# Routing of a top-1 mixture of experts: max_index, a rank by accumulated products, the last rows behind it, and unread products on TensorE

**Trace summary.** One profiled execution on the slowest core, in us unless ns is written; L12 is line 12 of the kernel. 1 busy time (PEld: TensorE's weight loads), 2 busy tenths in 40 slices (PEclk: granted clock), 3 DMA queues, 4 the chain that ended last, 5 costly groups with the idle time before them and its releaser, 6 DMA issues.

```text
span 207.8 us, 3816 instructions
## 1 busy us (share of the span) xinstructions
PE 171.1 (82%) x824; PEld 121.1 (58%) x825; DVE 164.4 (79%) x606; ACT 113.1 (54%) x294; POOL 139.9 (67%) x144
## 2 busy tenths in 40 slices
PE   0329698899898989531698899999999999999991
PEld 0215265757666638421365577777777777777770
DVE  2789899999999676794898998878787878795641
ACT  4689679998997770450143344444444444444430
POOL 1287889999999922004777777777777777654335
PEclk9999999879996969655589999999999999999999
DMA  6588356395989976580344333323333234211010
GB/s 161 186 303 303 114 192 198 123 371 172 341 288 268 304 201 205 152 267 26 104 106 115 120 93 114 103 88 105 95 100 103 84 88 104 110 46 53 34 57 0
DMA packets 20732, 31.16 MB, mean 150 GB/s; under 512 B 2559, under 2 KB 14343, under 8 KB 20713
## 3 DMA queue, kind: packets, MB, share of 16 engines
q1 hardware_dynamic: 16520, 21.24, 32.2%
q0 software_dynamic: 3744, 9.47, 15.1%
q10 hardware_dynamic: 448, 0.23, 0.4%
HBM read 22.41 MB, written 9.44 MB: 153 GB/s over the span
## 4 chain that ended last, share of the span: by engine, by line
PE 59%; DVE 24%; issue 6%; ACT 4%; DMA 3%; POOL 1%; SPq 1%; DVEq 0%; POOLq 0%; ACTq 0%
PE bank L818 20%; PE bank L838 14%; PE bank L715 5%; DVE sv L922 4%; PE bank L716 4%; PE bank L794 4%; PE bank L829 4%; DVE sk L922 3%; DVE six L902 3%; PE bank L727 3%; PE bank L685 3%; ACT shared L558 2%; DMA shared<-x 2%; DVE six L1078 1%; PE bank L705 1%
## 5 line engine op out<-in xcount | busy, mean ns | idle before, releaser
L465 POOL DMA_INDIRECT shared<-x_rows,get_id x39 | 37.8, 970 | 27.9 <-DVE get_id L1058 16.3
L818 PE MATMUL bank<-wgu,ngt 128*128 x156 | 54.4, 472 | 0.0
L471 POOL DMA_INDIRECT out<-ob,put_id x39 | 39.2, 1006 | 21.5 <-DVE ob L1154 12.9
L838 PE MATMUL bank<-wdn,hht 88*128 x156 | 40.0, 379 | 0.0
L640 ACT ACTIVATE sg<-bank,rstd 128x176 f32<-128x176 f32 x39 | 15.9, 407 | 37.0 <-PE bank L818 30.6
L818 PEld LDWEIGHTS bank<-wgu,ngt 128*128 128x128 f32 x156 | 27.4, 195 | 9.3 <-issue 1.1
L631 ACT ACTIVATE ngt<-bank 128x256 f32<-128x256 f32 x39 | 15.0, 384 | 26.5 <-PE bank L794 26.0
L838 PEld LDWEIGHTS bank<-wdn,hht 88*128 88x128 f32 x156 | 26.6, 190 | 2.2
L1138 DVE SCALAR_TENSOR_TENSOR hh<-bank,rstd,sg 128x176 f32<-128x176 f32 x39 | 15.5, 397 | 15.0 <-ACT sg L640 14.9
L794 PE MATMUL bank<-kc,ng 128*128 128x128 f32 x78 | 15.9, 286 | 7.9 <-DVE ng L1123 7.9
L409 POOL TENSOR_TENSOR x2t<-yt,shared 128x512 f32<-128x512 f32 x14 | 17.6, 1275 | 6.3 <-DVE yt L932 6.1
(11 more groups left out here) (103 smaller groups left out, 300.9 us busy)
## 6 DMA issues: line engine op xcount, KB each, us to landing
x_rows<-row SPq DMA_DIRECT2D x8, 528.0 KB, 5.3
shared<-ctx_t SPq DMA_DIRECT2D x8, 512.0 KB, 5.4
shared<-x_t SPq DMA_DIRECT2D x8, 512.0 KB, 4.6
shared<-x SPq DMA_DIRECT2D x7, 512.0 KB, 3.8
wgu<-gate_up_t SPq DMA_DIRECT2D x8, 352.0 KB, 5.4
wdn<-down_t SPq DMA_DIRECT2D x8, 176.0 KB
shared<-x_rows,get_id POOLq DMA_INDIRECT x39, 2.8
out<-ob,put_id POOLq DMA_INDIRECT x39, 2.4
```

The costliest lines, as they stand in the source:

```text
L465: pool.indirect_dma_start(out=xg[:, n, :], out_offset=None, in_=scratch, in_offset=bass.IndirectOffsetOnAxis(ap=get_id[:, n:n + 1], axis=0 ...
L471: pool.indirect_dma_start(out=out, out_offset=bass.IndirectOffsetOnAxis(ap=put_id[:, n:n + 1], axis=0), in_=ob[n % 4][:, :], in_offset=Non ...
L818: last = nc.tensor.matmul(gu_ps[k % 2][:, 0:2 * I], ngt[k][:, g, :], wgu_flat[:, g, bass.ds(at, 2 * I)], start=(g == 0), stop=(g == G - 1))
L838: last = nc.tensor.matmul(o_ps[k % 2][:, 0:C], hht[k][:, a, :], wdn_flat[:, a, bass.ds(at, C)], start=(a == 0), stop=(a == 1))
```

**Old kernel.**

| what | us |
|---|---|
| median of the runs | 209.03 |
| the profiled execution, its own time | 209.81 |
| its span in the trace | 207.8 |
| first and last work of FINAL's logits, rank and table | 79 to 97 |
| first gather starts | 95.94 |
| the first tile's transposes start | 100.06 |
| TensorE's mean granted clock, share of full speed, 80 to 84 us | 1.00 |
| the same, 84 to 88 us | 0.59 |
| the same, 88 to 104 us | 0.50 |
| the same, 104 to 108 us | 0.85 |
| the same, 108 us to the end | 1.00 |
| TensorE busy, 116 to 130 us | 13.85 of 14.00 |

**Reference program.**

```python
x = x + _L0_xattn_ref(64, 64, 256, w, u, _layernorm(x), ctx_2048)     # a scan over each sequence
h = _layernorm(x).reshape(-1, 256)
logits = jnp.einsum('th,eh->te', h, router_w)                         # 8 experts
top_vals, top_idx = jax.lax.top_k(logits, 2)
weight = jax.nn.softmax(top_vals, axis=-1)[:, 0]
expert = top_idx[:, 0]
act = silu(einsum('th,eih->eti', h, gate_w)) * einsum('th,eih->eti', h, up_w)   # I = 176
out_e = einsum('eti,ehi->eth', act, down_w)
x = x + out_e[expert of the token] * weight
```

**Modification.**

`keep_logits` and `first_best` are replaced for the last two blocks by `pick`, which takes the expert's number from `max_index`. FINAL's logits are computed by channel halves. The totals are accumulated by TensorE in PSUM: a product with ones for each tile adds that tile's counts to all later tiles and to a 33rd column, and the scan and the addition on VectorE are gone. The rows of LATE and FINAL stand behind the ranks in TensorE's order. Products that nobody reads (`turn_over`) are issued in three places: 20 before the table's products, 20 once the table is ready, 12 once the first gather has landed.

```diff
         cand = sb("cand", [P, NT, E])
         first = sb("first", [P, NT])
         hot = sb("hot", [P, E, NT], BF16)
+        place = sb("place", [P, 2 * JT, 8], mybir.dt.uint32)
         order_b = sb("order_b", [P, P], BF16)
         one_b = sb("one_b", [P, P], BF16)
         iota_b = sb("iota_b", [P, P], BF16)
         tile_b = sb("tile_b", [P, NT, 2], BF16)
-        same_e = sb("same_e", [P, E, NT])
         ones8 = sb("ones8", [P, E])
-        upto = sb("upto", [P, E, NT])
         based = sb("based", [P, E, NT])
         slot3 = sb("slot3", [P, E, NT])
         part_nt = sb("part_nt", [P, E])
...
         kt_ps, num_ps = bank[0:2], bank[4:6]
         decay_ps = (bank[3], bank[6])
         rwt_ps = bank[7][:, 0:G * E].rearrange("p (g e) -> p g e", e=E)
-        rank_ps = bank[0][:, 0:E * NT].rearrange("p (e i) -> p e i", e=E)
-        tot_ps = bank[1][:, 0:E * NT]
+        rank_ps = bank[1][:, 0:E * (NT + 1)].rearrange("p (e i) -> p e i", e=E)
         id_ps = bank[2][:, 0:2 * WIDE]
         ngt_ps, gu_ps, hht_ps, o_ps = bank[0:2], bank[2:4], bank[4:6], bank[6:8]
 
...
+        last_half_ready = sem("last_half_ready")
...
-            nc.gpsimd.memset(same_e[:, :, 1:NT], 1.0)
-            nc.gpsimd.memset(same_e[:, :, 0:1], 0.0)
...
                 i, h = t
                 pi, ph = back(t, 1, 2)
                 wait(pe, x2t_ready[h], 2 * i + 2)
-                if t == FINAL:
-                    wait(pe, eb_ready[h], 2 * i + 1)
-                else:
-                    wait(pe, logit_read[ph], pi + 1)
+                wait(pe, logit_read[ph], pi + 1)
                 for j in range(JT):
                     for g in range(G):
                         last = nc.tensor.matmul(logits_of(t)[:, j, :], x2t[h][:, g, j * P:(j + 1) * P], rwt[:, g, :],
                                                 start=(g == 0), stop=(g == G - 1))
+                last.then_inc(logit_ready[h], 1)
+
+            def last_logits():
+
+                i, h = FINAL
+                wait(pe, eb_ready[h], 2 * i + 1)
+                for g in range(G):
+                    if g == 0:
+                        wait(pe, x2t_ready[h], 2 * i + 1)
+                    else:
+                        pe.wait_ge(last_half_ready, 1)
+                    for j in range(JT):
+                        last = nc.tensor.matmul(logits_of(FINAL)[:, j, :], x2t[h][:, g, j * P:(j + 1) * P], rwt[:, g, :],
+                                                start=(g == 0 and j == 0), stop=(g == G - 1 and j == JT - 1))
                 last.then_inc(logit_ready[h], 1)
 
             def rows(t, q):
...
                         last = nc.tensor.transpose(kt_ps[g][:, j * P:(j + 1) * P], xn[h][:, j, g * P:(g + 1) * P], ident)
                     last.then_inc(kt_ready[h], 1)
 
+            def rank(a, b, count):
+
+                pe.wait_ge(hot_ready, count)
+                for n in range(a, b):
+                    nc.tensor.matmul(rank_ps[:, :, n:NT + 1], one_b[:, :],
+                                     hot[:, :, n:n + 1].to_broadcast([P, E, NT + 1 - n]), start=(n == 0), stop=False)
+                return nc.tensor.matmul(rank_ps[:, :, a:b], order_b[:, :], hot[:, :, a:b], start=False, stop=(b == NT))
+
             def step(t, s):
                 if active(s, 2):
                     read_out(back(t, 2, 2))
...
             run_blocks(step, 3, BLOCKS + 1)
             read_out(FINAL)
             logits(LATE)
-            logits(FINAL)
+            last_logits()
+
+            pe.wait_ge(eb_ready[FINAL[1]], BLOCKS)
+            rank(0, NT - 2 * JT, 1)
+            rank(NT - 2 * JT, NT - JT, 2)
+            rank(NT - JT, NT, 3).then_inc(rank_ready, 1)
             rows(LATE, 0)
             rows(LATE, 1)
-
-            pe.wait_ge(hot_ready, 3)
-            nc.tensor.matmul(bank[0][:, 0:E * NT], order_b[:, :], hot[:, :, :].rearrange("p e i -> p (e i)"), start=True, stop=True)
-            nc.tensor.matmul(tot_ps, one_b[:, :], hot[:, :, :].rearrange("p e i -> p (e i)"),
-                             start=True, stop=True).then_inc(rank_ready, 1)
             rows(FINAL, 0)
             rows(FINAL, 1)
+
+            def turn_over(count):
+                for n in range(count):
+                    nc.tensor.matmul(bank[5][:, 0:E * NT], one_b[:, :], hot[:, :, :].rearrange("p e i -> p (e i)"),
+                                     start=True, stop=True)
+
+            turn_over(20)
             pe.wait_ge(num_hi_ready, 2)
             for c, (a, b) in enumerate(LO_PARTS):
                 pe.wait_ge(at_lo_ready, c + 1)
...
             last.then_inc(id_ready, 1)
 
 
+            pe.wait_ge(table_ready, 1)
+            turn_over(20)
             pe.wait_ge(word_ready, 1)
             pe.wait_ge(wgu_in, 16 * E)
             pe.wait_ge(wdn_in, 16 * E)
...
                 if live(s, -1):
                     down(back(t, 1, 4), down_at[0])
 
+            pe.wait_ge(xg_in[0], 16)
+            turn_over(12)
             transpose_x((0, 0))
             transpose_x((0, 1))
             gate_up((0, 0), pe.snap(expert[0] * (2 * I)))
...
                 wait(dve, rows_ready[h], 2 * i)
                 wait(dve, logit_ready[h], i)
                 wait(dve, y_ready[h], 2 * i + G)
-                vec.tensor_tensor(x2t[h][:, 1, :], yt[h][:, 1, :], xt[h][:, 1, :], ALU.add).then_inc(x2t_ready[h], 1)
+                vec.tensor_tensor(x2t[h][:, 1, :], yt[h][:, 1, :], xt[h][:, 1, :], ALU.add)\
+                    .then_inc(last_half_ready if t == FINAL else x2t_ready[h], 1)
 
             def keep_logits(t):
 
...
                 link(vec.tensor_reduce(first[:, a:b], cand[:, a:b, :], AX.X, ALU.min))
                 vec.tensor_tensor(hot[:, :, a:b], kc[:, K_E8:K_E8 + E].unsqueeze(2).to_broadcast([P, E, b - a]),
                                   first[:, a:b].unsqueeze(1).to_broadcast([P, E, b - a]), ALU.is_equal).then_inc(hot_ready, 1)
+
+            def pick(t, at, a):
+
+                i, h = t
+                wait(dve, rows_out[h], 16 * i)
+                wait(dve, logit_ready[h], i + 1)
+                for j in range(JT):
+                    last = vec.max(row[h][:, j, TOP:TOP + 8], logits_of(t)[:, j, :])
+                link(last)
+                for j in range(JT):
+                    last = vec.max_index(place[:, at + j, :], row[h][:, j, TOP:TOP + 8], logits_of(t)[:, j, :])
+                last.then_inc(logit_read[h], 1)
+                dve.wait_ge(logit_read[h], i + 1)
+                vec.tensor_tensor(hot[:, :, a:a + JT], kc[:, K_IOTA:K_IOTA + E].unsqueeze(2).to_broadcast([P, E, JT]),
+                                  place[:, at:at + JT, 0].unsqueeze(1).to_broadcast([P, E, JT]), ALU.is_equal)\
+                    .then_inc(hot_ready, 1)
 
             def step(t, s):
                 before = back(t, 1, 2)
...
             first_best(0, NT - 2 * JT)
             divide(FINAL)
             add_half(FINAL)
-            keep_logits(LATE)
-            dve.wait_ge(logit_read[0], BLOCKS // 2)
-            first_best(NT - 2 * JT, NT - JT)
-            keep_logits(FINAL)
-            dve.wait_ge(logit_read[1], BLOCKS // 2)
-            first_best(NT - JT, NT)
+            pick(LATE, 0, NT - 2 * JT)
+            pick(FINAL, JT, NT - JT)
             dve.wait_ge(rank_ready, 1)
             dve.wait_ge(hot_ready, 3)
 
-            link(vec.tensor_tensor_scan(upto[:, :, :].rearrange("p e i -> p (e i)"), same_e[:, :, :].rearrange("p e i -> p (e i)"),
-                                        tot_ps, 0.0, ALU.mult, ALU.add))
-
-            link(vec.tensor_scalar(part_nt[:, :], upto[:, :, NT - 1], HALF, 1.0 / P, ALU.add, ALU.mult))
+            link(vec.tensor_scalar(part_nt[:, :], rank_ps[:, :, NT], HALF, 1.0 / P, ALU.add, ALU.mult))
             link(vec.tensor_scalar(nt_f[:, :], part_nt[:, :], ROUNDER, ROUNDER, ALU.add, ALU.subtract))
             link(vec.tensor_tensor_scan(end_f[:, :], ones8[:, :], nt_f[:, :], 0.0, ALU.mult, ALU.add))
             link(vec.tensor_sub(base[:, :], end_f[:, :], nt_f[:, :]))
-            link(vec.tensor_tensor(slot3[:, :, :], upto[:, :, :], rank_ps, ALU.add))
             link(vec.scalar_tensor_tensor(out=based[:, :, :], in0=base[:, :].unsqueeze(2).to_broadcast([P, E, NT]),
-                                          scalar=float(P), in1=slot3[:, :, :], op0=ALU.mult, op1=ALU.add))
+                                          scalar=float(P), in1=rank_ps[:, :, 0:NT], op0=ALU.mult, op1=ALU.add))
             link(vec.tensor_tensor(slot3[:, :, :], based[:, :, :], hot[:, :, :], ALU.mult))
             link(vec.reduce_sum(slot[:, :], slot3[:, :, :].rearrange("p e i -> p i e"), AX.X))
 
```

**Effect.** The kernel now needs 1.0% more time.

The changed kernel took 210.98 us (median of 5 runs, 210.19 to 211.25) against 209.03 us before (5 runs): a ratio of 1.0103 with a 95% interval of 1.0066 to 1.014, so it is slower, by 2.0 us. Forecast were 209.5 us and a range up to 210.7.

What follows compares the result with a forecast made beforehand. The start of the first gather, which waits for the table and the stores of rows, was taken to set the time: 209.0 + 0.6 (later gather) - 0.1 (clock full sooner) = 209.5 us, range 207.9 to 210.7.

Steps and rivals of the forecast that it cites:

- The mechanism: First gather's wait: the table comes sooner, but the stores of rows land later and end last, so its gain is lost.
- the gather starts 0.6 us later: First gather of rows: stores shift by 2.4 us, rows land at about 95.8, gather starts at about 96.5.
- The rank's products need about 2.1 us at full clock: TensorE after FINAL's logits: some 4,700 columns, from 82.96 to about 85.3 us, ending as the rank did before.
- The rows land when the last data has gone: Stores of rows before the change: last data gone at about 93.4 us, 1.6 us before the table at 95.0.
- Behind LATE's store 2.18 MB are left: Store queue: two experts' weights and FINAL's store follow LATE's, 2.18 MB, which took 8 us from the first byte.
- The table comes at 93.3 instead of 95.0: Table ahead of the gather: scan (0.69) and addition (0.42) go, pick saves about 0.5, TensorE is faster under its products.
- Unread products delay the first tile, hidden behind VectorE, and give 0.1 to 0.3 us back: Tile stage: transposes delayed by up to 1.5 us, hidden by VectorE's chain; full clock sooner gives 0.1 to 0.3 us.

**Why the prediction was wrong in its size.**

The main cause of the slowdown is that the first gather of rows now waits for the stores of rows and no longer for the table. The transposes of the last block but one (LATE) were put behind the ranks, so its store is issued 5.5 us after the logits instead of 1.7 us. Behind it in the same queue stand 1.06 MB of expert weights and the store of the last block (FINAL). In the changed kernel the last store landed 3.15 us after the table was ready; before, the table was the later of the two. From the first gather to the end all eight traces take 111.2 to 112.2 us, so the kernel's time follows the gather's start. Three measurements show the cause. With LATE's transposes alone put back ahead of the ranks the changed kernel took 208.89 us, level with the 208.7 us of the kernel before beside it (ratio 1.0007, 0.9982 to 1.0032); its gather starts 14.3 us after the logits, against 13.0 before the change and 16.0 with all of it, and faster output products, told below, make up for the 1.3 us. With that one move alone made in the old kernel it took 211.81 us (ratio 1.0153, 1.0098 to 1.0209). With the weights issued ahead of LATE's store, and the transposes left behind the ranks, the changed kernel took 206.78 us (ratio 0.992, 0.9881 to 0.996).

- **The mechanism: right.** The prediction said that the table's gain would be lost to the stores, that they would end last, and that the direction was slower.
- **Its size, "the gather starts 0.6 us later": the step that failed.** Measured inside the traces from a point that both kernels share, the start of the last block's output products, the gather starts 23.3 us after it in the changed kernel (73.02 to 96.34) and 21.8 us before the change (74.14 to 95.94): 1.5 us later, not 0.6. The medians say 2.0 us (1.4 to 2.9 by the interval). Counted from the end of the logits, where the prediction's sum begins, the gather is 3.0 us later, 2.4 more than forecast: two terms of the sum, below, were too small by 1.6 and 0.6 us, and some 0.2 us is spread over the rest.
- **"The rank's products need about 2.1 us at full clock": mis-sized, 3.7 us.** They ran from the logits' end at 80.34 to 84.07. The 24 first ones have 4,128 columns and took 3.29 us, 0.80 ns a column; the rate at half clock had been 0.91 ns a column (32 products of 80 columns in 2.34 us). The clock was at full until some 0.4 us after the logits, then at half (0.59 as the mean of 80 to 84 us), although the products followed each other without a gap. The prediction took the full clock of the stretch before for granted. These 1.6 us fell on both waits: on the stores, and on the table.
- **"The rows land when the last data has gone": a missing term of about 0.6 us.** The last data moved at about 94.8 us and the gather was released at 95.49 us. With the move alone made in the old kernel it was 94.1 and 94.70 us. So the slack of the stores in the kernel before was, by this estimate, about 1.0 us (data until 93.4, 0.6 us to the landing, table at 95.0), not 1.6. In its page "DMA: Bandwidth & Descriptors", section "Anatomy of one DMA", the Trainium skill says for transfers issued by GpSimd that the semaphore can't be updated before the last byte is confirmed as landed; these stores, issued by SyncE, show a delay of that kind.
- **"Behind LATE's store 2.18 MB are left": misread, without effect.** The 2.18 MB are all that moved in that stretch, LATE's own store included; behind it stand 1.6 MB. The time of the whole, 8 us from the first byte, was what the sum used, and it held: some 8 us again in the changed kernel, from about 86.7 to 94.8 us.
- **"The table comes at 93.3 instead of 95.0": wrong, and it did not matter.** Counted from the logits' end, the table was ready after 12.0 us in both kernels (82.96 to 95.02; 80.34 to 92.34). The scan (0.69 us) and the addition (0.42 us) did go, and max_index saved 0.26 us (1.71 us from the logits to the last one-hot, then 1.45), not 0.5: each of its four pairs of instructions took about 0.14 us. From the ranks' end to the table it took 8.3 us instead of 9.7, but the ranks ended 3.7 us after the logits instead of 2.4, and that gave all of it back. The last one-hot was ready at 81.79 us, so what max_index saved did not count: the ranks were still at work.
- **"Unread products delay the first tile, hidden behind VectorE, and give 0.1 to 0.3 us back": right in that they hardly count.** From the first gather to the end it took 111.9 us before and 111.8 after, and without them the changed kernel took 210.96 us, no different. The forecast gain is too small for these runs to show. Their effect on the clock was small as well: without them it was still at 0.93 from 88 to 92 us, and 0.50 from 92 to 96 us, where with them it was 1.00.
- **A gain that the prediction did not see.** The last block's output products took 3.4 us instead of 5.1 us, since the clock was at full there. That hides part of the loss, and the sum came nearer to the measured time by this luck: from the logits' end the gather is 3.0 us later (12.98, then 16.00 us), and 1.5 us of it is back ahead of that point. The gain is as large as what the half clock cost the ranks: before, the clock was at half from 74.5 to 77.9 us, under the output products, and in the changed kernel from 80.7 to 84.1 us, under the ranks. That the one stretch took the place of the other is not shown. The products took 3.4 us in all five profiles of kernels with the changed code, and 5.1 us in all three profiles with the old code, though that stretch of code is the same in both. The only difference in the instructions ahead of it, two fills of a small tile at the start, is not it: they stand in one of the five as well. Why the clock falls there in one and not in the other is not settled.

How much of the slowdown is due to the position of the transposes and how much to the longer ranks ahead of them is split by the traces only. With the old, short ranks ahead of the transposes LATE's store came 4.8 us (old kernel) and 4.6 us (changed kernel) after the logits, with the long ones 5.5 us, with the old order 1.7 us. So about four fifths of the store's delay is the position. The gather started 15.0 and 14.9 us after the logits with the short ranks, 16.0 with the long ones and 13.0 before, so of its 3.0 us about 2 are the position and 1 the ranks. The timed runs of the changed kernel with the old counts (median 210.94 us, 208.53 to 212.1) are too scattered to confirm it. Nor is it settled why the move alone cost 3.1 us in the old kernel where its trace shows a gather later by 2.0 us; that trace is from its lowest run, and 2.0 us is the lower end of the interval.

**What to carry to other kernels.**

Before work is moved out of the way of a critical chain, list every wait of the step that both feed, with the slack of each in the trace: here the second wait had about 1 us of slack and the move cost it over 3 us. A store that is issued late also holds back what stands behind it in its queue; loads that nobody needs yet but that stand between two stores are better issued before the first. Here that was worth 4.2 us of the median against the changed kernel, of which the gather's earlier start is 3.5 us and a clock that stayed at full behind it about 0.6 us. In the old kernel it was not tried. When TensorE's products are costed in a stretch to which new work is moved, give the sum at half clock too.

**What the runs showed of the hardware.**

TensorE's granted clock fell to half inside an unbroken run of products. In the changed kernel and the three others with its ranks it fell 0.3 to 0.5 us after the end of the last two blocks' logits products (8 columns each, 32 of them in the trace, over 3.9 us), while other products followed at once; in the changed kernel it was at full again at about 84.1 us. In the kernel before, it fell 1.8 us after the end of the same products, with the engine idle for 0.8 us just ahead of that, and stayed at half until about 105 us. In its page "TensorE: Matmul & The Clock Gate", section "The HAM clock gate", the Trainium skill ties the half clock to an idle engine and the full clock (2.4 GHz) to a busy one; here the engine was busy for 4.00 of 4.00 us by the profile (80 to 84 us) at a mean clock of 0.59, so busy time as the profile counts it did not hold the clock.

The queue's order decided when the last store landed. In its page "DMA: Bandwidth & Descriptors", section "Queues, rings and completion order", the Trainium skill says that each engine takes the descriptors of a ring in order. The runs agree: with 1.06 MB of weights ahead of it the last store's data was through 5.9 us after its issue (88.87 to about 94.8); with the weights moved ahead of both stores it was through 2.7 us after its issue (88.60 to about 91.3). The order also delayed the issue itself: the four loads kept SyncE from 86.26 to 88.76 us, between the two stores.
